# A transformer block on one core: key rotation moved to the long half, query cosine on GpSimd, output transposes moved into the FFN

## The chip, the cores and the metric

The kernel runs on one core of a Trainium2 chip. A core has TensorE (PE, matrix products and transposes), VectorE (DVE), ScalarE (ACT), GpSimd (POOL) and SyncE (SP, which issues DMAs). They share SBUF; the products of TensorE go to PSUM, eight banks of 128 x 512 fp32. The metric is the device time of one execution in microseconds (us); lower is better.

## The reference

One transformer block with adaptive layer norm on 1024 tokens of width 512. Query, key, value and output weights are 4-bit integers with one scale per 128 rows; there are 32 query heads and 8 key/value heads of 128.

```
mod = silu(c) @ wmod                       # 6 rows of 512: sa, ca, ga, sb, cb, gb (ga, gb kept away from 0)
h = layernorm(x) * (1 + ca) + sa
q, k, v = dequant_matmul(h, qw_q / qw_k / qw_v)      # w = (qw - 8) * scale of its 128 rows
q, k = q * cos + rotate_half(q) * sin, k * cos + rotate_half(k) * sin
attn = softmax(causal(q @ k.T / sqrt(128)))          # 4 query heads share a key/value head
x = x + ga * dequant_matmul(attn @ v, qw_o)
h = layernorm(x) * (1 + cb) + sb
x = x + gb * ((silu(h @ W_gate.T) * (h @ W_up.T)) @ W_down.T)      # hidden width 1792
```

## The kernel before

Each engine has its own instruction stream, written by hand; semaphores join them, and nothing reorders a stream. For precision a product's right operand is split into a rounded part (hi, made by ScalarE) and the rest (lo, made by VectorE or GpSimd), so most products are two or three matmuls.

The attention runs over 8 groups (one key/value head with its 4 query heads). A group has 8 units: units 0 to 3 are the four heads on the first 512 queries (the short half), units 4 to 7 the same heads on the second 512 (the long half, with up to 1024 keys). A unit has four tiles of 128 queries, t = 0 to 3, so there are 256 tiles. In iteration n TensorE makes the scores of tile n+1 (L1265 to L1269), transposes the probabilities of tile n-1 (L1278), does a part of probabilities times values for the unit before (L1317 to L1319), a quarter of a later query (L1241, L1242), quarters of the next group's keys and values, and "output blocks" (L1351, L1352): a head's context times 512 columns of the output weights, added up over the 32 heads. There are 256 blocks, four per unit. `block_slots` says in which iterations blocks stand, in which bank, and who adds them: VectorE adds straight from PSUM (`block_sum`, L893), or ScalarE copies (L738) and GpSimd adds (`block_add`, L647). What finds no iteration (13 blocks) is left for the end of the attention (TAIL_BLOCK).

In each iteration VectorE takes the row maximum of the scores (L951), sums a query quarter from PSUM (L910), makes the lo parts of the transposed probabilities in chunks of up to four 128 x 128 pieces (`turn`, L946), and sums output blocks. For rotation SyncE copies the query with its halves swapped; VectorE multiplies the query by the cosine (`q_cos_part`, L923, in the tile t = 1), GpSimd the swapped copy by the sine (L618) and adds the two (L625), ScalarE rounds (L755) and GpSimd makes the rest (L629), all for a query that is used one or two units later. The next group's keys go the same way: swapped copies at t = 0 and L608, L614 (GpSimd) and L927 (VectorE) at t = 1 of units 1 and 2, rounding (L759) and rest (`k_lo_part`) in unit 3 and in unit 0 of the next group. GpSimd also scales the context (L635), makes its lo part (L640) and turns the integer weights into fp32 (L603).

Group 7 has no next keys; VectorE and GpSimd do the second modulation there (L974 and others). At its end follow the second norm of the first 512 tokens (statistics, four transposed pieces that are scaled by `piece_z` and split), the 13 left-over blocks, and `turn_out` (L1386): 16 transposes of the second 512 tokens' output, which is kept with its columns on the partitions, and four copies (L886, L1234).

The FFN phase is a second program part: 28 steps of gate and up products (L1710, L1712) and down products (L1723, L1724), with weight casts by VectorE (L1624, L1628). At its start GpSimd multiplies the second tokens' attention output by the gate (L1584) and adds the input (L1588); their second norm runs beside steps 1 to 10.

Of the kernel before, what the change touches and what calls it, by code (L numbers as in the profile page):

```python
# [23 lines left out]
P = 128  # L24
# [71 lines left out]
def block_slots(g, u, t):  # L96
# [16 lines left out]
def all_blocks():  # L113
# [10 lines left out]
    blocks += [(number, "ACT" if number % 2 else "DVE") for number in range(first, NBLOCKS)]  # L124
# [36 lines left out]
TAIL_BANK = (7, 3, 4, 5, 7, 3, 4, 5, 7, 4, 5, 6, 7)  # L161
# [67 lines left out]
def attention_phase(nc, hT_hi, hT_lo, acc, ident, masks, kT_parts, pT_hi, pT_lo, x, z2, gates, mod_cols, raw,  # L229
# [7 lines left out]
    with ctx:  # L237
# [45 lines left out]
        LAST_OUT = [ps[:, 4, :], ps[:, 5, :], ps[:, 7, :], ps[:, 6, :]]  # L283
# [33 lines left out]
        out_turned, out_scaled, out_copied = sem("out_turned"), sem("out_scaled"), sem("out_copied")  # L317
# [7 lines left out]
        n2_z, n2_hi, n2_lo_even, n2_lo_odd = (sem("n2_" + n) for n in ("z", "hi", "lo_even", "lo_odd"))  # L325
# [157 lines left out]
        def _(sp):  # L483
# [98 lines left out]
        def _(pool):  # L582
# [36 lines left out]

            def q_add(w):  # L620
# [42 lines left out]
            first_piece_lo(pool, 6, n1_lo_even)  # L663
            q_sin_part(0)
# [17 lines left out]
            for n in range(NT):  # L682
# [49 lines left out]
        def _(act):  # L732
# [68 lines left out]

            def root(b):
# [42 lines left out]
            for n in range(NT):  # L845
# [18 lines left out]
                if (u, t) == (3, 1) and g + 1 < NKV:  # L864
                    k_hi(g + 1, 0)
# [14 lines left out]
            for n in range(KT):  # L880
                act.wait_ge(n2_z, n + 1)
                act.copy(hT_hi[:, n, 0:QB], PIECE_Z[n]).then_inc(n2_hi, 1)
            tail_copies(range(NBLOCKS - KT, NBLOCKS))
            for i in (1, 3):
                act.wait_ge(out_turned, TPB + i + 1)
                act.copy(acc[:, TPB + i, :], LAST_OUT[i]).then_inc(out_copied, 1)  # L886

        @block.vector
        def _(dve):
# [29 lines left out]
            def q_cos_part(w):  # L919
                dve.wait_ge(q_sums, (w + 1) * (KT - 1))  # L920
# [911 lines left out]
```

## Time and profile before

| | us |
|---|---|
| median of 3 runs | 1277.89 (1277.29 to 1278.38) |
| the profiled execution | 1280.21 |
| its span, first to last instruction | 1278.4 |
| TensorE busy | 1147.9 |
| VectorE busy | 975.5 |
| GpSimd busy | 719.1 |
| ScalarE busy | 634.7 |

The attention fills about the first 1107 us of the span, the FFN the rest. A steady group takes 126.8 us. TensorE's mean granted clock is 0.971 of the full one. In the rows an idle time stands in brackets with the instruction that ended it; "busy" of TensorE counts modelled ends of pipelined matmuls, which overlap: at full clock a matmul with 512 columns starts 0.23 us after the one before.

### The profile page before, as it was taken

How to read it: one execution, taken by the hardware profiler on the slowest of the kernel's cores; microseconds unless marked ns; L12 is line 12 of the kernel's file. 1: busy time of each engine (PE TensorE's matmuls, PEld its weight loads, DVE VectorE, ACT ScalarE, POOL GpSimd, SP SyncE). 2: the span in 40 equal slices, each digit the busy share in tenths (PEclk: the TensorE clock that was granted, in tenths of full speed). 3: DMA queues.
4: the chain of work that ended last, by engine and by line, in shares of the span. 5: the costliest groups of instructions: out<-in, count | busy, mean ns of one | idle time of the engine just before them, and what ended most of it. 6: DMA issues, size and time to landing. Idle time of an engine off the chain costs nothing. (4 is left out here: it accounts for less than half of the span.)

```text
span 1278.4 us, 19773 instructions
## 1 busy us (share of the span) xinstructions
PE 1147.9 (90%) x6624; PEld 947.8 (74%) x6624; DVE 975.5 (76%) x1619; ACT 634.7 (50%) x1381; POOL 719.1 (56%) x533
## 2 busy tenths in 40 slices
PE   3779999999999999999999999989997799699997
PEld 3457887788778877887788778877875678578786
DVE  6879788877887888778887878788888777654434
ACT  2256456545654575556555655565554454324221
POOL 2568548854875488549754974497456433701100
PEclk9789999999999999999999999999998899799999
DMA  5222212221222122122212221122133110122222
GB/s 206 66 70 81 67 42 59 66 66 43 64 68 61 42 67 75 50 48 70 67 51 51 67 67 50 51 59 75 44 108 106 33 59 12 67 75 74 62 75 90
DMA packets 46270, 84.80 MB, mean 66 GB/s; under 512 B 7308, under 2 KB 7564, under 8 KB 46172
## 3 DMA queue, kind: packets, MB, share of 16 engines
q1 hardware_dynamic: 46172, 83.55, 23.1%
q8 instruction: 55, 0.90, 0.3%
q14 instruction: 43, 0.35, 0.1%
HBM read 60.33 MB, written 2.23 MB: 49 GB/s over the span
## 5 line engine op out<-in xcount | busy, mean ns | idle before, releaser
L772 ACT CAST pT_hi<-ps 128x512 fp32r<-128x512 f32 (+3 forms) x384 | 172.6, 485 | 240.1 <-PE ps L1278 175.6
L946 DVE TENSOR_TENSOR pT_lo<-ps,pT_hi 128x512 fp32r<-128x512 f32 (+3 forms) x384 | 200.9, 551 | 72.7 <-ACT pT_hi L772 68.0
L777 ACT ACTIVATE probs<-ps,neg_max 128x256 f32<-128x256 f32 (+7 forms) x256 | 193.2, 755 | 95.3 <-DVE neg_max L951 94.4
L951 DVE TENSOR_REDUCE neg_max<-ps 128x1 f32<-128x256 f32 (+7 forms) x256 | 190.1, 743 | 32.0 <-PE ps L1269 31.9
L1317 PE MATMUL ps<-pT_hi,v_hi 128*128 128x256 f32 x640 | 194.7, 304 | 7.2 <-ACT o_scaled L738 4.1
L1319 PE MATMUL ps<-pT_hi,v_lo 128*128 128x256 f32 x640 | 180.7, 282 | 0.0
L1318 PE MATMUL ps<-pT_lo,v_hi 128*128 128x256 f32 x640 | 180.5, 282 | 0.0
L893 DVE SCALAR_TENSOR_TENSOR acc<-ps,s_cols,acc 128x512 f32<-128x512 f32 x193 | 141.3, 746 | 45.0 <-PE ps L1352 44.9
L1278 PE MATMUL ps<-ident,probs 128*128 128x128 f32 x1152 | 169.2, 274 | 0.6 <-DVE pT_lo L946 0.5
L1241 PE MATMUL ps<-hT_hi,wq 128*128 128x512 f32 x256 | 124.0, 484 | 45.6 <-DVE q_raw L910 16.6
L640 POOL TENSOR_TENSOR ctx_lo<-ctx_full,ctx_hi 128x512 fp32r<-128x512 f32 x63 | 94.7, 1503 | 113.5 <-ACT ctx_hi L795 113.5
L910 DVE SCALAR_TENSOR_TENSOR q_raw<-ps,s_cols,q_raw 128x512 f32<-128x512 f32 x192 | 142.3, 741 | 11.5 <-PE ps L1242 10.9
L1278 PEld LDWEIGHTS ps<-ident,probs 128*128 128x128 f32 x1152 | 133.6, 141 | 18.9 <-issue 1.7
L1265 PE MATMUL ps<-kT_hi,qT_hi 128*128 128x512 f32 (+2 forms) x384 | 136.8, 356 | 1.3 <-DVE v_raw L916 1.3
L1351 PE MATMUL ps<-ctx_hi,wo 128*128 128x512 f32 x256 | 110.3, 431 | 29.2 <-DVE q_raw L910 18.7
L1266 PE MATMUL ps<-kT_lo,qT_hi 128*128 128x512 f32 (+2 forms) x384 | 135.5, 353 | 0.0
L1267 PE MATMUL ps<-kT_hi,qT_lo 128*128 128x512 f32 (+2 forms) x384 | 135.5, 353 | 0.0
L629 POOL TENSOR_TENSOR qT_lo<-roped,qT_hi 128x512 fp32r<-128x512 f32 x64 | 83.1, 1298 | 88.1 <-ACT qT_hi L755 88.0
L1317 PEld LDWEIGHTS ps<-pT_hi,v_hi 128*128 128x128 f32 x640 | 121.8, 190 | 13.4 <-issue 12.0
L635 POOL TENSOR_TENSOR ctx_full<-ctx_full,z 128x512 f32<-128x512 f32 x63 | 81.1, 1288 | 87.9 <-ACT ctx_full L784 87.3
L1318 PEld LDWEIGHTS ps<-pT_lo,v_hi 128*128 128x128 f32 x640 | 122.0, 191 | 1.3
L1319 PEld LDWEIGHTS ps<-pT_hi,v_lo 128*128 128x128 f32 x640 | 121.7, 190 | 0.0
(193 smaller groups left out, 2536.9 us busy)
## 6 DMA issues: line engine op xcount, KB each, us to landing
w_int<-in_wjobs SPq DMA_DIRECT2D x80, 256.0 KB, 2.6
gates<-q_raw SPq DMA_DIRECT2D x128, 128.0 KB, 2.3
z<-r_scratch SPq DMA_DIRECT2D x63, 256.0 KB, 3.4
raw<-in_ffn SPq DMA_DIRECT2D x28, 384.0 KB, 3.0
k_sined<-k_raw SPq DMA_DIRECT2D x32, 128.0 KB, 2.3
pT_hi_place<-in_x SPq DMA_DIRECT2D x3, 1024.0 KB, 10.1
out<-acc SPq DMA_DIRECT2D x8, 256.0 KB, 3.0
ctx_hi_place<-in_wmod SPq DMA_DIRECT2D x1, 1024.0 KB, 5.5
```

The costliest lines, as they stand in the source:

```text
L772: act.copy(turned_parts(n, j0, nj)[0], chunk_view(n, c, nj)).then_inc(turn_hi, 1)
L777: act.activation(probs_view(n), scores_view(n), ACT.Exp, bias=neg_max[:, n % 2:n % 2 + 1], scale=-1.0, accum_out=row_sum[:, unit % 2, t:t ...
L893: dve.scalar_tensor_tensor(out=out_sums(k), in0=bank, scalar=out_scale(k), in1=out_sums(k), op0=ALU.mult, op1=ALU.add).then_inc(block_summ ...
L910: dve.scalar_tensor_tensor(out=q_raw[:, w % 2, :], in0=bank, scalar=q_scale(w, kt), in1=q_raw[:, w % 2, :], op0=ALU.mult, op1=ALU.add).the ...
L946: dve.tensor_tensor(lo, chunk_view(n, c, nj), f32(hi), ALU.subtract).then_inc(turn_lo, 1)
L951: dve.tensor_reduce(neg_max[:, n % 2:n % 2 + 1], view, AX.XY if len(view.shape) == 3 else AX.X, ALU.min).then_inc(min_ready, 1)
L1265: pe.matmul(out, qT_hi[:, unit % 2, q], kT_hi[:, c], start=True, stop=False)
L1266: pe.matmul(out, qT_hi[:, unit % 2, q], kT_lo[:, c], start=False, stop=False)
L1278: mm = pe.transpose(bank[:, j * P:(j + 1) * P], probs[:, n % 2, (j0 + j) * P:(j0 + j + 1) * P], ident[:, :])
L1317: pe.matmul(CTX[:, c], v_hi[:, j, :], pT_hi[:, at, c], start=(j == 0), stop=False)
L1318: pe.matmul(CTX[:, c], v_hi[:, j, :], pT_lo[:, at, c], start=False, stop=False)
L1319: mm = pe.matmul(CTX[:, c], v_lo[:, j, :], pT_hi[:, at, c], start=False, stop=(j == tiles - 1))
```

## The change

The computed result is the same. What moves:

1. The rotation of the next group's keys leaves units 1 to 3 (short half) for units 4 to 6 (long half): copies at t = 0 of units 4 and 6, products and sum at t = 3 of units 4 and 6, the first half's rounding in unit 5.
2. The query's product by the cosine goes from VectorE (t = 1) to GpSimd (t = 2, just ahead of the product by the sine).
3. VectorE sums the output blocks of the iteration before between the two chunks of `turn`, not behind both; at t = 3 of the long half the block in the context's bank comes ahead of the other.
4. In group 7 units 4 and 6 get two blocks in each iteration, as unit 5 had, and the last iteration two; 8 blocks are left for the end in place of 13, and ScalarE copies three of them.
5. Two of the second norm's statistics of the first tokens come ahead, and two of the four pieces are scaled by ScalarE (`piece_z`).
6. `turn_out` of the second tokens goes into the FFN, eight transposes behind step 1 and eight behind step 2. VectorE multiplies them by the gate as it reads them from PSUM, which takes the place of four copies and of L1584 on GpSimd. The second norm of these tokens moves two steps on, the transposes of that norm one.

```
@@ block_slots
-        return {1: [("PROJ", "DVE")] * 2, 3: [("PROJ", "DVE")]}.get(t, [])
+        return {1: [("PROJ", "DVE")] * 2, 3: [("PROJ", "DVE")] * 2}.get(t, [])
     if t == 3:
-        return [("PROJ", "DVE"), ("CTX", "DVE")]
-    more = t == 2 or (g + 1 == NKV and u == UNITS - 3)
+        return [("CTX", "DVE"), ("PROJ", "DVE")]
+    more = t == 2 or g + 1 == NKV
@@ SyncE
-                if t == 0 and u in (1, 2) and g + 1 < NKV:
-                    k_swap(g + 1, u - 1)
+                if t == 0 and u in (4, 6) and g + 1 < NKV:
+                    k_swap(g + 1, u // 2 - 2)
@@ GpSimd
+            def q_cos_part(w):
+                pool.wait_ge(q_sums, (w + 1) * (KT - 1))
+                if w:
+                    pool.wait_ge(q_roped, w)
+                pool.tensor_tensor(cosed, q_raw[:, w % 2, :], cosT[:, q_columns(w)], ALU.mult).then_inc(q_cos, 1)
...
                 if t == 2 and unit + 2 < NU:
+                    q_cos_part(unit + 2)
                     q_sin_part(unit + 2)
                     q_add(unit + 2)
-                if t == 1 and u in (1, 2) and g + 1 < NKV:
-                    k_sin_part(g + 1, u - 1)
-                    k_add(g + 1, u - 1)
+                if t == 3 and u in (4, 6) and g + 1 < NKV:
+                    k_sin_part(g + 1, u // 2 - 2)
+                    k_add(g + 1, u // 2 - 2)
@@ ScalarE
-                if (u, t) == (3, 1) and g + 1 < NKV:
+                if (u, t) == (5, 1) and g + 1 < NKV:
                     k_hi(g + 1, 0)
@@ VectorE
-                    turn(n - 2)
+                    turn(n - 2, 0, 1)
+                    for k, bank, engine in BLOCKS_AT.get(n - 1, ()):
+                        if engine == "DVE":
+                            block_sum(k, BANKS[bank])
+                    turn(n - 2, 1, 2)
...
-                for k, bank, engine in BLOCKS_AT.get(n - 1, ()):
-                    if engine == "DVE":
-                        block_sum(k, BANKS[bank])
...
-                if t == 1 and unit + 2 < NU:
-                    q_cos_part(unit + 2)
-                if t == 1 and u in (1, 2) and g + 1 < NKV:
-                    k_cos_part(g + 1, u - 1)
-                if (u, t) == (3, 2) and g + 1 < NKV:
+                if t == 3 and u in (4, 6) and g + 1 < NKV:
+                    k_cos_part(g + 1, u // 2 - 2)
+                if (u, t) == (5, 3) and g + 1 < NKV:
                     k_lo_part(g + 1, 0)
@@ TensorE, end of the attention
-            for i in range(TPB):
-                turn_out(TPB + i, LAST_OUT[i])
@@ FFN, GpSimd
-                pool.tensor_tensor(x[:, i, :], x[:, i, :], gates[:, 0, :], ALU.mult).then_inc(residual_scaled, 1)
@@ FFN, VectorE (second_norm)
+                if m in OUT_AFTER:
+                    p = OUT_AFTER.index(m)
+                    dve.wait_ge(out_turned, p + 1)
+                    for k in range(2):
+                        dve.tensor_tensor(x[:, TPB + 2 * p + k, :], out_bank(p, k), gates[:, 0, :],
+                                          ALU.mult).then_inc(residual_scaled, 1)
@@ FFN, TensorE
+            def turn_out(p):
+                wait_slot(SLOTS.index(("out", p)))
+                for k in range(2):
+                    i = 2 * p + k
+                    for block in range(KT):
+                        mm = pe.transpose(out_bank(p, k)[:, block * P:(block + 1) * P],
+                                          x[:, ST + block, i * P:(i + 1) * P], ident[:, :])
+                mm.then_inc(out_turned, 1)
```

Three places show what the streams look like. First VectorE in tiles 1 and 2 of unit 4 of a steady group, before; `neg_max` is the row maximum, `acc` an output block's sum, `gates<-q_raw,cosT` the cosine product and `q_raw` a query quarter's sum:

```order
L951 TENSOR_REDUCE neg_max<-ps 128x1
L946 TENSOR_TENSOR pT_lo<-ps,pT_hi 128x4x128
L893 SCALAR_TENSOR_TENSOR acc<-ps,s_cols,acc 128x512
L923 TENSOR_TENSOR gates<-q_raw,cosT 128x512
L951 TENSOR_REDUCE neg_max<-ps 128x1
L910 SCALAR_TENSOR_TENSOR q_raw<-ps,s_cols,q_raw 128x512
L946 TENSOR_TENSOR pT_lo<-ps,pT_hi 128x4x128
L946 TENSOR_TENSOR pT_lo<-ps,pT_hi 128x128
L893 SCALAR_TENSOR_TENSOR acc<-ps,s_cols,acc 128x512
```

The same place of the changed kernel, whose lines are some ten numbers higher:

```order
L963 TENSOR_REDUCE neg_max<-ps 128x1
L958 TENSOR_TENSOR pT_lo<-ps,pT_hi 128x4x128
L911 SCALAR_TENSOR_TENSOR acc<-ps,s_cols,acc 128x512
L963 TENSOR_REDUCE neg_max<-ps 128x1
L928 SCALAR_TENSOR_TENSOR q_raw<-ps,s_cols,q_raw 128x512
L958 TENSOR_TENSOR pT_lo<-ps,pT_hi 128x4x128
L911 SCALAR_TENSOR_TENSOR acc<-ps,s_cols,acc 128x512
L958 TENSOR_TENSOR pT_lo<-ps,pT_hi 128x128
```

The cosine product is gone from between the block sum and the next row maximum, and the second block sum stands between the two chunks.

Second GpSimd in unit 2 before, where the next keys' product and sum (L608, L614) stand between the rest of a query (L629) and the rest of a context (L640):

```order
L629 TENSOR_TENSOR qT_lo<-roped,qT_hi 128x512
L608 TENSOR_TENSOR k_sined<-k_sined,sinT 128x512
L614 TENSOR_TENSOR k_raw<-k_raw,k_sined 128x512
L640 TENSOR_TENSOR ctx_lo<-ctx_full,ctx_hi 128x512
L603 TENSOR_SCALAR wk<-w_int 128x512
L618 TENSOR_TENSOR gates<-gates,sinT 128x512
L625 TENSOR_TENSOR roped<-gates 128x512
```

And GpSimd at the end of a unit of the long half in which keys are rotated, with the start of the next unit, in the changed kernel:

```order
L624 TENSOR_TENSOR gates<-q_raw,cosT 128x512
L618 TENSOR_TENSOR gates<-gates,sinT 128x512
L631 TENSOR_TENSOR roped<-gates 128x512
L608 TENSOR_TENSOR k_sined<-k_sined,sinT 128x512
L614 TENSOR_TENSOR k_raw<-k_raw,k_sined 128x512
L603 TENSOR_SCALAR wv<-w_int 128x512
L641 TENSOR_TENSOR ctx_full<-ctx_full,z 128x512
L635 TENSOR_TENSOR qT_lo<-roped,qT_hi 128x512
```

The query's cosine product (L624) stands ahead of the one by the sine, and the keys follow the query's sum, ahead of a weight cast and the next context's scaling (L641).

Third GpSimd from the end of the attention into the FFN, before (the branches are the change of program part):

```order
L647 TENSOR_TENSOR acc<-acc,o_scaled 128x512 x5
L480 TENSOR_TENSOR hT_lo<-probs,hT_hi 128x512 x2
L647 TENSOR_TENSOR acc<-acc,o_scaled 128x512 x2
L237 UNCONDITIONAL_BRANCH
L1581 UNCONDITIONAL_BRANCH
L1584 TENSOR_TENSOR acc<-acc,gates 128x512
L1588 TENSOR_TENSOR acc<-acc,pT_hi_place 128x512
```

and after:

```order
L653 TENSOR_TENSOR acc<-acc,o_scaled 128x512 x2
L480 TENSOR_TENSOR hT_lo<-probs,hT_hi 128x512 x2
L653 TENSOR_TENSOR acc<-acc,o_scaled 128x512
L237 UNCONDITIONAL_BRANCH
L1589 UNCONDITIONAL_BRANCH
L1595 TENSOR_TENSOR acc<-acc,pT_hi_place 128x512 x4
```

Four of the block additions and the products by the gate are gone from GpSimd's stream there.

## Rows read from the trace of the kernel before

**Rows 1.** The page, part 1: busy time, share of the span, instructions.

```profile
PE 1147.9 (90%) x6624; PEld 947.8 (74%) x6624; DVE 975.5 (76%) x1619; ACT 634.7 (50%) x1381; POOL 719.1 (56%) x533
```

**Rows 2.** Windows: length, busy PE, PEld, DVE, ACT, POOL (instructions), granted clock, DMA.

```profile
460.00:472.20 12.20, 10.88 (x66) 8.75 (x64) 10.82 (x19) 7.85 (x21) 11.34 (x10) 1.00 0.25 65
472.20:485.00 12.80, 12.00 (x70) 9.34 (x69) 10.28 (x20) 9.18 (x24) 12.48 (x10) 1.00 0.23 63
485.00:501.40 16.40, 14.33 (x86) 11.66 (x84) 13.59 (x20) 9.81 (x20) 15.83 (x12) 1.00 0.30 82
...
610.40:628.20 17.80, 15.62 (x86) 12.61 (x84) 13.68 (x20) 9.81 (x20) 17.15 (x13) 0.90 0.29 76
619.30:623.00 3.70, 3.62 (x10) 2.62 (x11) 1.72 (x5) 0.50 (x2) 3.54 (x4) 0.59 0.05 17
...
1120.00:1240.00 120.00, 118.37 (x521) 96.31 (x522) 56.30 (x107) 33.58 (x53) 10.28 (x8) 1.00 0.24 73
```

**Rows 3.** Waits, whole span: engine, line, ended by: total, times, longest.

```profile
PE ps L1351 <- DVE q_raw L910: 18.7, 30, 1.9
PE ps L1241 <- DVE q_raw L910: 16.6, 18, 3.9
```

**Rows 4.** Timeline of VectorE, group 3, unit 4: start, length, instruction, idle before.

```profile
489.99 0.74 DVE L893 SCALAR_TENSOR_TENSOR acc<-ps,s_cols,acc 128x512 f32<-128x512 f32 x1
490.65 1.61 DVE L923 TENSOR_TENSOR gates<-q_raw,cosT 128x512 f32<-128x512 f32 x1
492.19 1.08 DVE L951 TENSOR_REDUCE neg_max<-ps 128x1 f32<-128x896 f32 x1
```

**Rows 5.** Timeline of TensorE at the same place.

```profile
491.42 0.71 PE L1278 MATMUL ps<-ident,probs 128*128 128x128 f32 x5
493.98 0.50 PE L1351 MATMUL ps<-ctx_hi,wo 128*128 128x512 f32 x1 [1.85 <-DVE q_raw L910]
```

**Rows 6.** Timeline of VectorE, group 3, unit 2.

```profile
466.13 1.17 DVE L923 TENSOR_TENSOR gates<-q_raw,cosT 128x512 f32<-128x512 f32 x1
467.22 1.77 DVE L927 TENSOR_TENSOR k_raw<-k_raw,cosT 128x512 f32<-128x512 f32 x1
```

**Rows 7.** Timeline of TensorE at the same place.

```profile
470.37 0.50 PE L1241 MATMUL ps<-hT_hi,wq 128*128 128x512 f32 x1 [0.88 <-DVE q_raw L910]
```

**Rows 8.** Timeline of ScalarE, group 3, unit 3.

```profile
476.01 0.62 ACT L755 CAST qT_hi<-roped 128x512 fp32r<-128x512 f32 x1 [0.67 <-POOL roped L625]
```

**Rows 9.** Timeline of GpSimd, group 3, units 2 and 4.

```profile
466.70 1.74 POOL L608 TENSOR_TENSOR k_sined<-k_sined,sinT 128x512 f32<-128x512 f32 x1
...
493.35 1.28 POOL L629 TENSOR_TENSOR qT_lo<-roped,qT_hi 128x512 fp32r<-128x512 f32 x1
```

**Rows 10.** Timeline of TensorE at the start of group 3.

```profile
436.68 0.36 PE L1317 MATMUL ps<-pT_hi,v_hi 128*128 128x256 f32 x1 [0.43 <-DVE acc L893]
```

**Rows 11.** Timeline of VectorE, group 3, end of unit 4 and unit 5.

```profile
500.50 0.75 DVE L893 SCALAR_TENSOR_TENSOR acc<-ps,s_cols,acc 128x512 f32<-128x512 f32 x1 [0.82 <-PE ps L1352]
...
509.11 0.68 DVE L923 TENSOR_TENSOR gates<-q_raw,cosT 128x512 f32<-128x512 f32 x1
```

**Rows 12.** Groups by line and form: count, busy us, mean ns, idle before.

```profile
L927 DVE TENSOR_TENSOR k_raw<-k_raw,cosT 128x512 f32<-128x512 f32 x16 | 24.4, 1528 | 1.7 <-DMA k_sined<-k_raw 1.7
L618 POOL TENSOR_TENSOR gates<-gates,sinT 128x512 f32<-128x512 f32 x64 | 84.3, 1317 | 9.3 <-DMA gates<-q_raw 5.7
```

**Rows 13.** Waits of TensorE in units 5 and 6 of group 7.

```profile
PE ps L1351 <- DVE acc L893: 2.9, 2, 1.8
```

**Rows 14.** Timeline of TensorE, end of the attention and start of the FFN.

```profile
1103.36 3.65 PE L1386 MATMUL ps<-ident,acc 128*128 128x128 f32 x16 [5.38 <-POOL acc L647]
1109.79 0.80 PE L1710 MATMUL ffn_ps<-hT_hi,ffn_w_gu 128*128 128x512 f32 x1 [2.78 <-DVE ffn_w_gu L1624]
```

**Rows 15.** Timeline of VectorE there.

```profile
1107.94 3.47 DVE L1624 CAST ffn_w_gu<-raw 128x1024 fp32r<-128x1024 f16 x2 [1.06 <-PEq L237]
```

**Rows 16.** Timeline of TensorE in the FFN: eight transposes of the second norm.

```profile
1172.98 1.04 PE L1736 MATMUL ffn_ps<-ident,pT_lo_place 128*128 128x128 f32 x8
```

More of the change, by code:

```diff
@@ L123, in all_blocks @@
     first = len(blocks)
-    blocks += [(number, "ACT" if number % 2 else "DVE") for number in range(first, NBLOCKS)]
+    blocks += [(number, "ACT" if number in (NBLOCKS - 7, NBLOCKS - 5, NBLOCKS - 3) else "DVE") for number in range(first, NBLOCKS)]
     return blocks, at, first
@@ L324, in attention_phase @@
             sem("n2_" + n) for n in ("stats", "aggr", "var", "std", "rstd", "xn", "turned"))
-        n2_z, n2_hi, n2_lo_even, n2_lo_odd = (sem("n2_" + n) for n in ("z", "hi", "lo_even", "lo_odd"))
+        n2_z_even, n2_z_odd, n2_hi, n2_lo_even, n2_lo_odd = (
+            sem("n2_" + n) for n in ("z_even", "z_odd", "hi", "lo_even", "lo_odd"))
         block = ctx.enter_context(nc.Block())
@@ L879, in _ @@
             tail_copies(range(TAIL_BLOCK, NBLOCKS - KT))
-            for n in range(KT):
-                act.wait_ge(n2_z, n + 1)
-                act.copy(hT_hi[:, n, 0:QB], PIECE_Z[n]).then_inc(n2_hi, 1)
+            piece_hi(0)
+            piece_z(1)
+            piece_hi(1)
+            piece_hi(2)
+            piece_z(3)
+            piece_hi(3)
             tail_copies(range(NBLOCKS - KT, NBLOCKS))
-            for i in (1, 3):
-                act.wait_ge(out_turned, TPB + i + 1)
-                act.copy(acc[:, TPB + i, :], LAST_OUT[i]).then_inc(out_copied, 1)
         @block.vector
@@ L940, in v_lo_part, with turn @@
                     .then_inc(v_lo_done, 1)
-            def turn(n):
-                for c, (j0, nj) in enumerate(chunks_of(n)):
+            def turn(n, first=0, last=2):
+                for c, (j0, nj) in list(enumerate(chunks_of(n)))[first:last]:
                     hi, lo = turned_parts(n, j0, nj)
@@ L1468, in _ @@
                 parts = pv_parts(n)
-                between = len(parts) > 1 and len(blocks) > 1
+                between = len(parts) > 0 and len(blocks) > 1
                 for k, (side, j0, j1) in enumerate(parts):
-                    if k and between:
+                    if between and k == len(parts) - 1:
                         out_block_at(n, blocks[0][0], blocks[0][1])
@@ L1510, in _ @@
                 tail_block(k)
-            for i in range(TPB):
-                turn_out(TPB + i, LAST_OUT[i])
 STEPS = NB * MT
-TURN_AFTER = (9, 10)
+TURN_AFTER = (10, 11)
+OUT_AFTER = (1, 2)
 def slot_uses():
@@ L1523, in slot_uses @@
         uses.append(("step", m))
+        if m in OUT_AFTER:
+            uses.append(("out", OUT_AFTER.index(m)))
         if m in TURN_AFTER:
@@ L1566, in piece, with out_bank @@
             return ps[:, 2 * slot_of("turn", n // 2) + n % 2, :]
+        def out_bank(p, k):
+            return ps[:, 2 * slot_of("out", p) + k, :]
         @block.sync
@@ L1697, in wait_slot @@
                     pe.wait_ge(product, number + 1)
+                elif kind == "out":
+                    pe.wait_ge(residual_scaled, 2 * number + 2)
                 else:
@@ L1741, in _ @@
                     turn(number)
+                elif kind == "out":
+                    turn_out(number)
                 else:
```

66 lines of the change are left out of this document (32 added, 34 removed).

## The prediction

> **What bounds the kernel now.** I read the busy shares first: TensorE is busy for 90% of the span, VectorE for 76%, GpSimd for 56% [rows 1]. Then stretches of the program [rows 2]. In the FFN TensorE is busy for 118.4 of 120 us, so nothing that VectorE or GpSimd does there counts; in the attention it is busy for only 14.3 of 16.4 us in one unit and for 10.9 of 12.2 in another. The attention is a train of small waits of TensorE, and a change is worth what it takes off those. The list of waits says for what: 18.7 us at the first matmul of an output block (L1351) and 16.6 us at that of a query quarter (L1241), both for VectorE's sum of a query quarter, L910 [rows 3]. VectorE is not the bound by its share; it is late in certain iterations, because an elementwise product stands ahead of the sum. The timelines show which. "Unit" is one head with 512 queries, u counts the eight units of a group (0 to 3 short, 4 to 7 long) and t its four tiles. Groups 1 to 6 run alike, and I take one and multiply.
>
> **Query cosine off VectorE, unit 4.** VectorE ends a block sum (L893) at 490.73, runs the cosine product L923 for 1.61 us, and starts the row maximum (L951) at 492.19; only then comes L910 [rows 4]. TensorE, done with its transposes, which stand behind the scores and start at 491.42, idles 1.85 us for that sum [rows 5]. Without L923 the maximum starts between 490.73, where VectorE is free, and 491.42, where the scores are surely there: 0.8 to 1.5 us earlier. I take 1.1: 1.1 x 6 = **-6.6 us**. What is late next is the maximum itself, 1.08 us, which stays, so some 0.8 us of the wait remains.
> In four of the six groups the wait has a second price. Unit 4 takes 17.8 us there against 16.4 in the group traced above, and the stretch behind the wait has a granted clock of 0.59, nearer to the lower level, 1.2 GHz, than to 2.4 [rows 2]; ahead of it TensorE had idled. If a wait of 0.8 us no longer brings this, 17.8 - 16.4 = 1.4 is saved four times: **-5.8** with the fractions. The bounds are 0 and that; I take all of it, since the same 1.85 us left two of the groups undisturbed, and half of it leaves more room.
>
> **Query and key cosine off VectorE, unit 2.** L923 (1.17) and the keys' L927 (1.77) stand in a row ahead of the maximum [rows 6], and TensorE idles 0.88 for the sum behind it [rows 7]. With 2.8 us gone, all of it goes: 0.9 x 6 = **-5.4**. In unit 1 the other half of the keys is rotated in the same way. What is left of the 16.6 us [rows 3] after unit 2 is 11.2 over the whole program; I give unit 1 a fifth of that: -0.4 x 6 = **-2.4**, bounds 0 and -5. The keys' swapped copies, two DMAs on SyncE's queue, move with them, three tiles ahead of their use, and wait for nobody.
> **Unit 3.** ScalarE idles 0.67 us for the rotated query (L625 on GpSimd) before it can round it [rows 8], because GpSimd is full: a unit earlier the keys' product (L608, 1.74 us) [rows 9] and their sum (of L618's kind, 1.3) ran ahead of it. These 3.0 us leave. I take the 0.67 as the late part: -0.7 x 6 = **-4.2**, bounds 0 and -6, since the query's cosine product, 1.3 us, comes onto the same engine.
> **Group boundary.** The first left part of a context (L1317) waits 0.43 for a block sum [rows 10]. Now the context's block comes ahead of the other, and its sum between the two chunks of a turn instead of behind them: -0.5 x 6 = **-3.0**, bounds -1 and -5.
>
> **What the long half pays.** There the keys' two products (L927) and a rounding of the keys come onto VectorE, 0.68 us each alone, the price of L923 while GpSimd idles; ahead of a block sum VectorE idles 0.82 [rows 11]. Alone they are half hidden: +0.4 a group. But L927 averages 1.53 us where it stood, beside GpSimd's work [rows 12]. If both products take that, 2 x 0.85 more: +2.1 a group. Over seven groups the ends are +2.8 and +15; I take **+6**, nearer the low end, because GpSimd has idle time in units 5 to 7. The new GpSimd sum of the keys waits for VectorE's product, with a weight cast and the next context's scaling queued behind it; the cast is for a weight used a unit later, and covers that.
> **GpSimd's side.** The query's product costs it about 1.32 us, as L618 does [rows 12], where VectorE alone takes 0.68. That is 64 products, some 84 us more on an engine that is 56% busy. I price it at nothing on the path while its deadlines hold: the rounding rest of the next query, L629, runs at 493.35 for a unit that begins at 501.4 [rows 2, 9], and is done at 494.6, so 6.8 us lie between. Units 2 to 4 are where it is full; see the second rival.
>
> Two notes of the Trainium skill bear on this. VectorE's block sum reads PSUM and one SBUF tile and took 0.74 us with GpSimd at work, while L923 and L927, with two SBUF tiles, took 1.61 and 1.77 there against 0.68 alone [rows 4, 6, 11]. The Trainium skill, SBUF — State Buffer, "Who interferes with whom", states this: a VectorE instruction with two SBUF inputs contends with GpSimd's reads, one with at most one does not; the trace agrees. By it the contended end, +15 in place of +6, would be the one for the long half, and the time 1261. The other speaks against the change: the Trainium skill, Perfetto Trace Analysis, "Optimizing Scalar/DVE Operations", warns that offloading between these two engines may not help, as they share a port. By it the -6.6 and -5.4 would not come, and the time would be 1264; the rows show the product itself as the thing that is late, and the instructions that stay on VectorE in those places mostly read PSUM.
>
> **Group 0 and group 7.** Group 0 runs without output blocks ahead, and its start waits on weights: -1.5, bounds 0 and -3. In group 7's short half VectorE also does the second modulation's sums; four products of at least 0.68 leave: -2.2, bounds 0 and -8. In its long half, five output blocks move from the end into units 4 and 6 and the last unit; two blocks in one iteration cost 2.9 us of waiting for a block sum in unit 5 [rows 13]. Four of the moved blocks bring 4 x 0.46 = 1.85 us of matmuls into two units, with 0 to 2.9 of waiting in each: +1.8 to +7.7. The earlier block sum helps: **+4.5**. At the end they free nothing, since TensorE waits there for the second norm of the first tokens. VectorE takes two of that norm's statistics earlier and hands two of its four scalings to ScalarE; I count that at nothing, inside the bounds of the next part.
> **The end of the attention.** TensorE idles 5.38 us before the 16 transposes of the output (L1386), these take 3.65, and then it idles 2.78 until the FFN's first matmul: 11.8 us from its last output block [rows 14]. Now the transposes are gone from there. What remains: VectorE's last sum and rounding rest (1.4 us, estimated from rows of the same kind), 1.06 of change of program part and a cast [rows 15], together 3.9 to 5.0: -7.3. The transposes come into the FFN, where TensorE is full, at the price of eight there, 1.04 [rows 16]: +2.1. VectorE's four products by the gate are covered by the FFN, where it is busy for 56 of 120 us. Net **-5.2**, bounds -8 and -3.
>
> **Sum.** -6.6 -5.8 -5.4 -2.4 -4.2 -3.0 -1.5 -2.2 -5.2 = -36.3; +6 +4.5 = +10.5; together -25.8. The profiled execution took 1280.2 (span 1278.4), which gives 1254.4; the median of the runs lies 2.3 below it: **1252**.
>
> **Rivals.** First, the waits are handed on: what follows L910, ScalarE's rounding and copies, ends them next. If only unit 2, unit 4 with its clock, and the end gain, and the long half pays the contended 15: -5.4 -6.6 -5.8 -5.2 +15 +4.5 = -3.5, that is 1274; with half of that contention -11, 1267. For it: the average of L927 is more than twice the price alone. Against: in units 2 and 4 nothing but VectorE is late, and GpSimd has gaps in the long half.
> Second, slower than before: **GpSimd becomes the bound** in units 2 to 4. It is busy there for 11.3 + 12.5 + 15.8 = 39.6 of 41.4 us [rows 2]. Three cosine products add 4.0; the keys take 3.0 out of unit 2 and put 3.0 into unit 4: 43.6, while TensorE now wants these units in 41.4 - 0.9 - 0.7 - 1.1 = 38.7. So GpSimd is 5 us late by the end of unit 4. If its queue holds up the scores of unit 5 by all of that, seven times, 35 us come back: 1287. It decides once the lag passes the 6.8 us that L629 has now, or a smaller slack of the context's rounding; from 3.7 us a group on, handed on in full, the kernel is slower. For it: GpSimd has hardly an idle moment in unit 4. Against: L629 of unit 5 stands ahead of the work added in unit 4, so its lag is that of unit 3 alone, 2 us, and in unit 5 the queue drains.
> Third, the change does more than the sum: the keys' products are hidden in the long half, and group 7's short half gains 8 in place of 2.2: -25.8 - 6 - 5.8 = -37.6, that is 1240.
> Fourth, the cosine product doesn't leave the path at all, since GpSimd's rotated query comes later by as much as VectorE is freed: then only the end is gained, 1273 to 1277.
>
> **How the numbers follow.** The sum, 1244 to 1262: 0.55. Waits handed on, 1262 to 1275, mostly below 1270: 0.18. More than the sum, 1234 to 1244: 0.12. Only the end, 1270 to 1279: 0.06. GpSimd the bound, 1281 to 1290: 0.09. The range 1236 to 1270 takes in the first and most of the next two, about 0.8. A measurement can tell some 0.2%, 2.6 us, from no change; the last two cases and the upper end of the second give it 0.05: faster 0.86, same 0.05, slower 0.09.
>
> **What would show it.** Right: in unit 4 the row maximum directly behind the block sum and TensorE's idle below 1 us at that output block; unit 4 at the same length in all groups; no wait for L910 in unit 2; between the last output block and the FFN's first matmul under 5.5 us. Wrong: GpSimd busy without a break past the end of unit 5 with ScalarE waiting for it; row maxima in units 5 and 7 late behind a 1.5 us key product; two blocks of group 7 with waits of 2 us in each unit.

## The result, and the profile after

| | before | after |
|---|---|---|
| median, us | 1278.14 (1277.29 to 1280.91, 4 runs) | 1251.08 (1247.15 to 1252.48, 4 runs) |
| ratio, 95% interval | | 0.9779 (0.9763 to 0.9794) |
| the profiled execution, us | 1280.21 | 1247.15 |
| its span, us | 1278.4 | 1245.3 |

The change gains 27.1 us by the medians; 1252 was forecast. The profiled executions lie farther apart, 33.1 us of span: of the changed kernel it is the fastest of the four, of the kernel before one of the slower. So the trace overstates the gain by some 6 us; unit 4 and the FFN's start, below, may hold a part of them.

The page of the changed kernel, part 1, against [rows 1]:

```profile
PE 1127.1 (91%) x6624; PEld 939.0 (75%) x6624; DVE 916.5 (74%) x1559; ACT 633.1 (51%) x1377; POOL 767.9 (62%) x589
```

GpSimd has 49 us more, not 84: the cosine products bring 84, but four block additions and four products by the gate are gone and the rounding rests of the context (L646) average 1.30 us where they took 1.50.

The windows of one steady group, units 2 to 6, and one of the FFN's start, against [rows 2] (length, busy PE, PEld, DVE, ACT, POOL, granted clock, DMA):

```profile
449.00:459.50 10.50, 10.26 (x66) 8.66 (x64) 7.84 (x17) 7.75 (x20) 9.65 (x9) 1.00 0.26 66
459.50:470.90 11.40, 11.16 (x70) 9.30 (x69) 8.28 (x17) 8.49 (x21) 11.16 (x10) 1.00 0.26 67
470.90:486.10 15.20, 14.20 (x83) 11.57 (x82) 12.06 (x19) 9.65 (x20) 14.72 (x12) 1.00 0.34 97
486.10:505.60 19.50, 18.49 (x119) 15.61 (x118) 15.77 (x25) 10.26 (x21) 16.65 (x13) 1.00 0.25 77
505.60:524.80 19.20, 18.37 (x119) 15.56 (x118) 15.48 (x25) 9.62 (x20) 9.76 (x8) 1.00 0.18 47
...
1078.20:1084.40 6.20, 6.16 (x26) 5.02 (x27) 2.42 (x5) 1.76 (x3) 0.00 (x0) 1.00 0.21 63
```

Units 2 to 4 took 12.2, 12.8 and 16.4 or 17.8 us; they take 10.5, 11.4 and 15.2, and TensorE is busy nearly throughout in the first two. GpSimd is too: 9.65 of 10.5, 11.16 of 11.4, 14.72 of 15.2 us.

At the output block of unit 4 TensorE idles 0.77 us where it idled 1.85 [rows 5], since the row maximum now stands directly behind the block sum. TensorE, then VectorE:

```profile
477.30 0.71 PE L1283 MATMUL ps<-ident,probs 128*128 128x128 f32 x5
478.78 0.50 PE L1356 MATMUL ps<-ctx_hi,wo 128*128 128x512 f32 x1 [0.77 <-DVE q_raw L928]
```

```profile
475.87 0.74 DVE L911 SCALAR_TENSOR_TENSOR acc<-ps,s_cols,acc 128x512 f32<-128x512 f32 x1
476.98 1.09 DVE L963 TENSOR_REDUCE neg_max<-ps 128x1 f32<-128x896 f32 x1 [0.36 <-PE ps L1274]
477.98 0.74 DVE L928 SCALAR_TENSOR_TENSOR q_raw<-ps,s_cols,q_raw 128x512 f32<-128x512 f32 x1
```

At the group's start there is a wait that the kernel before did not have, in the timeline of TensorE, and VectorE's two sums that it waits behind:

```profile
424.23 0.63 PE L1283 MATMUL ps<-ident,probs 128*128 128x128 f32 x4
425.92 0.66 PE L1283 MATMUL ps<-ident,probs 128*128 128x128 f32 x4 [1.06 <-DVE pT_lo L958]
```

```profile
423.39 0.69 DVE L958 TENSOR_TENSOR pT_lo<-ps,pT_hi 128x512 fp32r<-128x512 f32 x1 [0.36 <-ACT pT_hi L781]
424.00 1.40 DVE L911 SCALAR_TENSOR_TENSOR acc<-ps,s_cols,acc 128x512 f32<-128x512 f32 x2
425.32 0.55 DVE L958 TENSOR_TENSOR pT_lo<-ps,pT_hi 128x384 fp32r<-128x384 f32 x1
```

TensorE's second four transposes want the bank that the second chunk is read from, and that chunk stands behind 1.40 us of block sums. The wait comes once in each of groups 1 to 7.

In the long half the keys' product stands ahead of the row maximum and takes 1.22 us in unit 4's last iteration; TensorE idles 0.82 at the next output block. VectorE, then TensorE:

```profile
486.30 1.22 DVE L939 TENSOR_TENSOR k_raw<-k_raw,cosT 128x512 f32<-128x512 f32 x1
487.44 0.81 DVE L963 TENSOR_REDUCE neg_max<-ps 128x1 f32<-128x640 f32 x1
488.18 0.73 DVE L928 SCALAR_TENSOR_TENSOR q_raw<-ps,s_cols,q_raw 128x512 f32<-128x512 f32 x1
```

```profile
488.96 0.50 PE L1356 MATMUL ps<-ctx_hi,wo 128*128 128x512 f32 x1 [0.82 <-DVE q_raw L928]
```

At the end TensorE idles 3.54 us between the last output block and the FFN's first matmul, against 11.8 with the transposes [rows 14]:

```profile
1074.30 0.40 PE L1357 MATMUL ps<-ctx_lo,wo 128*128 128x512 f32 x1
1078.24 0.49 PE L1725 MATMUL ffn_ps<-hT_hi,ffn_w_gu 128*128 128x512 f32 x1 [3.54 <-DVE ffn_w_gu L1631]
```

### The profile page after: what moved, and what is told of

The parts are those of the page before. It is cut to its first block and busy times, and to the rows that moved or that the text cites. A ratio compares the mean times of both kernels' runs of the same rounds, so it can differ in the third digit from the quotient of the medians.

```text
span 1245.3 us, 19759 instructions
## 1 busy us (share of the span) xinstructions
PE 1127.1 (91%) x6624; PEld 939.0 (75%) x6624; DVE 916.5 (74%) x1559; ACT 633.1 (51%) x1377; POOL 767.9 (62%) x589
## 5 line engine op out<-in xcount | busy, mean ns | idle before, releaser
L958 DVE TENSOR_TENSOR pT_lo<-ps,pT_hi 128x512 fp32r<-128x512 f32 (+3 forms) x384 | 210.8, 551 | 72.9 <-ACT pT_hi L781 71.5
L911 DVE SCALAR_TENSOR_TENSOR acc<-ps,s_cols,acc 128x512 f32<-128x512 f32 x197 | 144.2, 745 | 68.2 <-PE ps L1357 67.9
L928 DVE SCALAR_TENSOR_TENSOR q_raw<-ps,s_cols,q_raw 128x512 f32<-128x512 f32 x192 | 142.7, 743 | 16.7 <-PE ps L1247 16.0
L646 POOL TENSOR_TENSOR ctx_lo<-ctx_full,ctx_hi 128x512 fp32r<-128x512 f32 x63 | 82.1, 1302 | 102.8 <-ACT ctx_hi L804 101.8
L1356 PE MATMUL ps<-ctx_hi,wo 128*128 128x512 f32 x256 | 110.6, 432 | 31.4 <-DVE q_raw L928 18.7
L641 POOL TENSOR_TENSOR ctx_full<-ctx_full,z 128x512 f32<-128x512 f32 x63 | 81.2, 1289 | 54.5 <-ACT ctx_full L793 53.4
```

The source lines that it names most:

```text
L911: dve.scalar_tensor_tensor(out=out_sums(k), in0=bank, scalar=out_scale(k), in1=out_sums(k), op0=ALU.mult, op1=ALU.add).then_inc(block_summ ...
L928: dve.scalar_tensor_tensor(out=q_raw[:, w % 2, :], in0=bank, scalar=q_scale(w, kt), in1=q_raw[:, w % 2, :], op0=ALU.mult, op1=ALU.add).the ...
L958: dve.tensor_tensor(lo, chunk_view(n, c, nj), f32(hi), ALU.subtract).then_inc(turn_lo, 1)
```

## The experiments

All medians stand against the same kernel before, whose median was 1277.4 to 1277.7 us in these comparisons, from 4 to 10 executions of each run. "E1" and so on number the runs.

**E1, the cosine product back on VectorE.**

```
@@ GpSimd, t == 2
-                    q_cos_part(unit + 2)
@@ VectorE, end of the iteration
+                if t == 1 and unit + 2 < NU:
+                    q_cos_part(unit + 2)
```

> The changed kernel (1251.1 us) with the query's cosine product back on VectorE, all else as changed. Theory: the product itself was what came late in unit 4. Then unit 4 pays its 1.1 us a group again, and the clock behind the wait in some groups (up to 12.2 us together), while unit 2, where the keys' product stays away, pays next to nothing: 1260 to 1266. Rival: what counted was that the keys' work left the short half, and the cosine product may stand on either engine: 1250 to 1255.

Measured: 1276.3 us, ratio 0.9990 (0.9978 to 1.0002). The cosine product is worth 25 us in the changed kernel, twice what unit 4 was to pay. The windows of units 3, 4 and 6 show where:

```profile
466.70:479.10 12.40, 11.35 (x70) 9.35 (x69) 9.34 (x18) 8.45 (x21) 12.07 (x10) 1.00 0.34 99
479.10:495.30 16.20, 14.29 (x84) 11.59 (x83) 13.28 (x20) 9.71 (x20) 13.44 (x10) 1.00 0.25 67
514.40:534.40 20.00, 18.40 (x119) 15.54 (x118) 16.71 (x26) 9.62 (x20) 8.78 (x7) 1.00 0.15 41
```

Unit 3 is 1.0 us longer than with the cosine on GpSimd, unit 4 0.9 to 1.0, unit 6 0.8, and unit 7, not shown, 0.8. There the product takes 1.15 to 1.44 us on VectorE, and most of that arrives at the end. Units 0 to 2 are as long as in the changed kernel, and unit 5 is 0.3 us shorter in four of the six steady groups and 0.8 longer in two. In unit 3 TensorE waits 0.8 us for a query quarter's sum ahead of another quarter (L1247), where the changed kernel has no such wait. TensorE's waits for that sum at an output block, group 3, in E1:

```profile
PE ps L1357 <- DVE q_raw L919: 5.0, 7, 1.7
```

and in the changed kernel:

```profile
PE ps L1356 <- DVE q_raw L928: 2.5, 4, 0.8
```

Unit 4's wait is 1.7 us again, but unit 4 takes 16.2 us in all six steady groups, so the price by the clock did not come back with it. Both theories fall in size: the product counts, and in more places than unit 4.

**E2, the keys back in units 1 to 3.**

```
@@ SyncE, GpSimd, VectorE
-  u in (4, 6): copies at t == 0, products and sum at t == 3
+  u in (1, 2): copies at t == 0, products and sum at t == 1
@@ ScalarE k_hi(g + 1, 0), VectorE k_lo_part(g + 1, 0)
-  (u, t) == (5, 1), (5, 3)
+  (u, t) == (3, 1), (3, 2)
```

> The changed kernel with the keys' rotation back in units 1 to 3 and the query's cosine product on GpSimd. Theory: the short half pays again in units 1 to 3 on both engines, GpSimd above all, which has no room there for 3.0 us more (10.1, 9.7 and 11.2 us busy of 11.8, 10.5 and 11.4): 2 to 4 us a group, and the long half gets back the 1.1 us a group that it pays: 1258 to 1272. Rival: the keys' place matters little once the cosine product is off VectorE: 1244 to 1253.

Measured: 1274.68 us, ratio 0.9975 (0.9965 to 0.9986); slower than either theory had it. Unit 3, its window:

```profile
471.10:488.20 17.10, 13.07 (x70) 10.42 (x69) 10.58 (x19) 9.06 (x24) 16.69 (x14) 0.90 0.22 59
```

It takes 17.1 us against 11.4, and GpSimd is busy for 16.7 of them. ScalarE and TensorE there:

```profile
478.45 0.62 ACT L764 CAST qT_hi<-roped 128x512 fp32r<-128x512 f32 x1 [4.24 <-POOL roped L631]
...
479.91 0.69 ACT L754 ACTIVATE q_raw<-ps,s_cols 128x512 f32<-128x512 f32 x1
```

```profile
480.65 0.50 PE L1246 MATMUL ps<-hT_hi,wq 128*128 128x512 f32 x1 [3.70 <-ACT q_raw L754]
```

ScalarE takes its work in order: for 4.24 us it waits to round the rotated query that GpSimd has not added up yet (L631), and behind that stands its copy of another query's first quarter (L754), for whose bank TensorE waits 3.70 us. This is the rival of the bound on GpSimd, in the unit where its work is thickest, but by another way than the prediction had: through ScalarE's queue, not through L629. Not all of the 5.7 us is the wait: in the 3.4 us behind it the granted clock is 0.63, and over unit 3 it is 0.80 to 0.90 in five of the six steady groups. The long half is faster than in the changed kernel, 18.6, 18.7 and 18.0 us in units 5 to 7 against 19.4, 19.2 and 18.2: in the changed kernel the keys cost it 1.5 us a group.

**E7, the cosine product twice on GpSimd.**

```
+                pool.tensor_tensor(cosed, q_raw[:, w % 2, :], cosT[:, q_columns(w)], ALU.mult).then_inc(q_cos_once, 1)
+                pool.wait_ge(q_cos_once, w + 1)
                 pool.tensor_tensor(cosed, q_raw[:, w % 2, :], cosT[:, q_columns(w)], ALU.mult).then_inc(q_cos, 1)
```

> The changed kernel with the query's cosine product made twice in a row on GpSimd (the second writes what the first wrote), so 64 more instructions of 1.3 us, some 84 us. It measures GpSimd's slack. Theory: the deadlines hold; units 2 to 4 run up a lag of some 2.3 us, which unit 5 takes in: 1251 to 1258. Rival, GpSimd at its bound in units 1 to 4: 1.3 us each in four units of seven groups come through, 1280 to 1290.

Measured: 1274.17 us, ratio 0.9962 (0.9945 to 0.9978), 23 us more than the changed kernel: of 84 us more on GpSimd over a quarter arrives at the end. The theory that the deadlines hold fell, and the rival's 1280 was not reached. The places are units 3 and 4, 1.0 and 1.8 us longer in the steady groups. ScalarE in unit 3:

```profile
474.12 0.62 ACT L767 CAST qT_hi<-roped 128x512 fp32r<-128x512 f32 x1 [1.18 <-POOL roped L634]
...
475.59 0.69 ACT L757 ACTIVATE q_raw<-ps,s_cols 128x512 f32<-128x512 f32 x1
```

In the changed kernel ScalarE does not wait ahead of that rounding, but the room is small. GpSimd's sum, then the rounding on ScalarE:

```profile
460.34 1.30 POOL L631 TENSOR_TENSOR roped<-gates 128x512 f32<-128x512 f32 x1
462.30 0.65 ACT L764 CAST qT_hi<-roped 128x512 fp32r<-128x512 f32 x1
```

The sum ends 0.66 us before the rounding starts. With one product more in each unit ScalarE waits 1.18 us there and 2.09 in unit 4, where TensorE waits 1.6 us at an output block for a copy of that kind.

**E5, the output's transposes in the FFN, alone, on the kernel before.**

```
@@ TensorE, end of the attention
-            for i in range(TPB):
-                turn_out(TPB + i, LAST_OUT[i])
@@ FFN: turn_out, second_norm, TURN_AFTER as in the changed kernel
```

> The kernel before (1278.1 us) with one part of the change alone: the 16 transposes of the second tokens' output made in the FFN. Theory by the terms of the sum: 7.3 us gone between the last output block and the FFN's first matmul, 2.1 paid in the FFN: 1271 to 1274; with a full clock at the FFN's start, as in the changed kernel's trace (1.00 against 0.59 in the first 6 us), 3 us more: 1268 to 1271. Rival: the end waits for the last block sums anyway and gains only the transposes' own time: 1275 to 1278.

Measured: 1273.82 us, ratio 0.9964 (0.9951 to 0.9977): 3.8 us, a little less than the -5.2 of the sum. TensorE idles 6.15 us there, not 3.54, and the FFN starts with matmuls 0.43 us apart, as before:

```profile
1101.89 0.79 PE L1715 MATMUL ffn_ps<-hT_hi,ffn_w_gu 128*128 128x512 f32 x1 [6.15 <-DVE ffn_w_gu L1621]
1102.48 0.63 PE L1717 MATMUL ffn_ps<-hT_lo,ffn_w_gu 128*128 128x512 f32 x1
1102.91 0.63 PE L1715 MATMUL ffn_ps<-hT_hi,ffn_w_gu 128*128 128x512 f32 x1
```

The FFN takes 169.0 us from its first matmul to the end of the span, against 167.1 in the changed kernel, whose start runs at the full clock (last section). What else the changed kernel gains here should come from the other edits at the end, among them the blocks' engines and the pieces on ScalarE; that is not shown, since these were not tried one by one.

**E3, the block sums behind both chunks everywhere.**

```
-                    turn(n - 2, 0, 1)
-                    (block sums)
-                    turn(n - 2, 1, 2)
+                    turn(n - 2)
...
+                (block sums)
```

> The changed kernel with the block sums behind both chunks of a turn, as before, all else as changed. The change's trace has a new wait of 1.06 us in unit 0, tile 1, for the second chunk, which stands behind two sums. Theory: with the sums behind, this wait goes and the old 0.43 returns, and the long half's waits for block sums grow by 0.2 to 0.3 three times a group: 1248 to 1254. Rival, as the prediction had it: the order is worth 3 us and more at the group's boundary: 1254 to 1258.

Measured: 1257.05 us, ratio 0.9848 (0.9823 to 0.9873): 6 us slower. The rival's time, but not for its reason: unit 0 is 1.0 us shorter, so the order loses at the boundary, and units 5 to 7 are 0.4 to 0.7 us longer each, so there, where the working counted nothing, the changed kernel's order gains 1.8 us a group.

**E4, behind both chunks only in a group's first iteration.**

```
+                    cut = 2 if (u, t) == (0, 0) else 1
+                    turn(n - 2, 0, cut)
                     (block sums)
+                    turn(n - 2, cut, 2)
```

> The changed kernel with the block sums behind both chunks in the first iteration of a group only, where the new wait of 1.06 us stands. Theory: the wait falls to the 0.4 us of before, 0.6 in seven groups: 1246 to 1248. Rival: the wait goes to the context's part that needs those sums, and nothing is won: 1250 to 1253.

Measured: 1243.79 us, ratio 0.9734 (0.9716 to 0.9753): 7.3 us faster than the changed kernel, about the wait of 1.06 in seven groups (7.4), and faster than either theory had it. In unit 0 of group 3 the wait is gone and the old 0.43 at L1317 has not come back. The new wait was a loss of its own.

**E6, group 7's blocks as before.**

```
-    more = t == 2 or g + 1 == NKV
+    more = t == 2 or (g + 1 == NKV and u == UNITS - 3)
```

(with one block in the last iteration and 13 left for the end)

> The changed kernel with group 7's blocks as before: two in each iteration in unit 5 alone, one in the last iteration, 13 left for the end. Theory: units 4 and 6 of group 7 lose 6.9 us together, and the end pays less than 3 for five more blocks, because it waits for the second norm anyway: 1244 to 1248. Rival: the end pays for them what the units saved, since its matmuls run beside idle times: 1250 to 1256.

Measured: 1241.89 us, ratio 0.9719 (0.9704 to 0.9733): 9.2 us faster than the changed kernel. Units 4 to 6 of group 7 and the end up to the FFN, in E6 and then in the changed kernel:

```profile
970.90:987.40 16.50, 14.59 (x85) 11.74 (x84) 14.19 (x22) 9.42 (x19) 10.69 (x9) 1.00 0.17 49
987.40:1009.70 22.30, 19.49 (x117) 16.35 (x116) 14.87 (x24) 9.25 (x19) 10.22 (x9) 0.92 0.22 72
1009.70:1026.00 16.30, 15.87 (x110) 13.94 (x108) 12.54 (x21) 9.36 (x19) 3.76 (x4) 1.00 0.07 17
1026.10:1072.40 46.30, 35.27 (x221) 29.66 (x220) 35.88 (x62) 22.40 (x40) 21.45 (x18) 0.93 0.13 46
```

```profile
970.90:992.20 21.30, 17.18 (x87) 13.27 (x86) 15.79 (x24) 9.41 (x19) 10.51 (x9) 0.92 0.14 38
992.20:1013.00 20.80, 17.99 (x117) 15.21 (x116) 14.87 (x24) 9.25 (x19) 10.32 (x9) 1.00 0.26 77
1013.00:1033.20 20.20, 17.32 (x115) 14.87 (x114) 14.13 (x23) 9.24 (x19) 3.86 (x4) 1.00 0.04 14
1033.20:1078.20 45.00, 32.31 (x213) 28.11 (x211) 34.75 (x61) 20.24 (x37) 17.31 (x15) 0.92 0.14 48
```

The two units save 4.8 and 3.9 us, unit 5 loses 1.5, and the end takes only 1.3 us longer with five blocks more: 5.9 us by these windows. The whole traces lie only 4.3 us apart, since E6's FFN takes 168.7 us against 167.1; what makes up the rest of the medians' 9.2 is not shown. That the blocks free little at the end held: five of them bring back 1.3 us.

**E8, the keys ahead of the block sums.** The keys' two products and the rounding rest, at the same iterations of the long half, behind the first chunk.

```
                     turn(n - 2, 0, 1)
+                    if t == 3 and u in (4, 6) and g + 1 < NKV:
+                        k_cos_part(g + 1, u // 2 - 2)
+                    if (u, t) == (5, 3) and g + 1 < NKV:
+                        k_lo_part(g + 1, 0)
```

> The changed kernel with the keys' product and rounding rest on VectorE at the same three iterations of the long half, but behind the first chunk of the turn and ahead of the block sums, where VectorE idles 0.2 to 1.1 us for TensorE's blocks, in place of the iteration's end ahead of the row maximum. Theory: they are hidden there, and TensorE's waits in the first tiles of units 5 and 6 (0.99 and 0.80 us) fall to the 0.44 of unit 7: 0.9 us a group, 1244 to 1247. Rival: VectorE is late by the same amount wherever they stand: 1250 to 1253.

Measured: 1250.14 us, ratio 0.9777 (0.9755 to 0.9798), no different from the changed kernel. Both theories hold in part: units 5, 6 and 7 are 0.8, 0.3 and 0.2 us shorter, and unit 4 is 1.1 longer, where TensorE now waits for the block sum:

```profile
PE ps L1356 <- DVE acc L911: 1.2, 1, 1.2
```

**E11, the context's block second at t = 3, as before.**

```
-        return [("CTX", "DVE"), ("PROJ", "DVE")]
+        return [("PROJ", "DVE"), ("CTX", "DVE")]
```

> The changed kernel with the order of the two blocks at t = 3 of the long half as before, the one in the shared bank ahead of the context's. Theory: TensorE waits again for the query quarter's sum at the first of them, 0.44 us in three or four units of eight groups, and the group's boundary loses its gain: 1258 to 1268. Rival, as the working had it for the long half: what the block no longer waits, the next query quarter waits: 1250 to 1254.

Measured: 1254.83 us, ratio 0.9824 (0.9809 to 0.9838): the order of the two blocks is worth 3.7 us, between the two theories. Units 5 to 7 are 0.2 us longer each, and unit 0 as long as in the changed kernel.

**E9 and E10, the best of these together.** E9 is the changed kernel with the edits of E4 and E6; E10 is E9 with the edit of E8 for units 5 and 6 only, unit 4's product left where it was.

> The changed kernel with two edits that each made it faster alone: the sums behind both chunks in a group's first iteration (7.3 us less), and group 7's blocks as before (9.2 less). Theory: they touch different places and add up: 1233 to 1237. Rival: part of both was the same wait at the start of group 7 or at the end: 1238 to 1242.

> The kernel of the run e9_cut_old, with the keys' product of unit 6 and the rounding rest of unit 5 ahead of the block sums, and the product of unit 4 left at the iteration's end, where moving it cost 1.07 us in unit 4. Theory: units 6 and 7 gain 0.35 and 0.2 us in seven groups, 3 to 5 us in all: 1229 to 1233. Rival: unit 5 keeps its loss and the rest moves on as in the run where all three were moved, 0.2 a group: 1233 to 1237.

Measured: E9 1235.96 us, ratio 0.9675 (0.9659 to 0.9691); E10 1231.52 us, ratio 0.9640 (0.9626 to 0.9655). The two edits of E9 add up to 15.1 of 16.5 us, and 4.4 more come with the keys; both runs lie in their first range. E10 is faster than both kernels, by 46 us and by 19.6 us. Its page, part 1:

```profile
PE 1128.8 (92%) x6624; PEld 941.8 (77%) x6624; DVE 919.2 (75%) x1556; ACT 635.2 (52%) x1380; POOL 774.9 (63%) x592
```

## Why the prediction was right, and which of its steps were not

The total came within 1 us of the median, and the terms did not; that it came so near is luck. From the two traces, by unit, in us of the span:

| step | predicted | trace |
|---|---|---|
| unit 4, the wait and the clock, groups 1 to 6 | -12.4 | -12.2 |
| unit 2 | -5.4 | -9.9 |
| unit 1 | -2.4 | -4.0 |
| unit 3 | -4.2 | -8.9 |
| group boundary (unit 0) | -3.0 | +2.0 |
| units 5 to 7, groups 0 to 6 | +6 | +7.6 |
| group 0, up to unit 5 | -1.5 | -1.9 |
| group 7, units 0 to 3 | -2.2 | -4.2 |
| group 7, units 4 to 6 | +4.5 | +6.9 |
| the end and the FFN | -5.2 | -8.3 |
| sum | -25.8 | -32.9 |

Six gains came out larger than forecast, by 16.3 us together, and four places came out worse, by 9.2. By the traces the sum is off by 7.1 us; the medians, which lie 6 us closer together than the traces, hide it.

*Unit 4* came as the prediction put it, the remaining wait too: 0.8 us forecast, 0.77 in the trace. All six steady groups have the same length there, as the prediction wanted to see. But the second price, -5.8, is a matter of the execution: in the profiled execution of E5, whose attention is that of before, unit 4 takes 17.8 or 17.9 us in two of the six groups, not in four. Part of the 6 us by which the traces overstate the gain may lie here; how much was not measured.

*Units 1 to 3* were mis-sized. The gains are nearly twice the sum's, because only the waits at VectorE's sum and ScalarE's 0.67 us were priced. By the starts of TensorE's matmuls, against the distance that they have at full clock (0.23 us for 512 columns), unit 2 of group 3 had stalls of 0.26, 0.51 and 1.04 us and unit 3 of 0.51, 0.30, 0.46 and 0.20; one of 0.4 is left in each, for ScalarE. The short ones, which no row of the prediction showed, went too. Nor do the gains in units 1 and 2 need both products to leave VectorE, as the step had it: in the steady groups units 0 to 2 last as long in E1 and in E2 as in the changed kernel, to 0.1 us, so either move alone brings them. Unit 3 is the one of the three that needs both, as shown below.

*The boundary* failed in sign. The step "the first left part waits 0.43 for a block sum; now its sum stands between the two chunks: -0.5 x 6" left out who waits for the second chunk. The trace shows TensorE idle for 1.06 us for it, and E4, which puts the sums of that one iteration back behind both chunks, gains 7.3 us.

*The long half* held in sign and size as a total, 1.1 us a group net, but not in what it is made of. E2 shows 1.5 for the keys, of which the rest of the change gives back 0.4. By E3 and E11 units 5 to 7 would be 1.8 and 0.6 us a group longer without the new orders of sums and blocks, which the sum had put at nothing there.

*GpSimd's side* was the step nearest to failing, and its reason failed. "Its deadlines hold: 6.8 us lie between" the end of L629 and the unit that needs it. The deadline is another one: ScalarE's rounding of the rotated query, which stands ahead of a copy on ScalarE's queue. [rows 8] had shown it, 0.67 us late already, and it was read as a gain and not as the measure of GpSimd's slack. E7 spends that slack: 1.3 us more a unit cost 23 us. In units 2 to 4 of the changed kernel no row of GpSimd's timeline shows idle time, from 449.6 to 488.7, so it is on its bound there, though ScalarE does not wait for it, and the second rival was nearer than 0.09 made it. The rival's working also put the keys' 3.0 us into unit 4. They run from 486.9 on, in unit 5, and the windows of units 2 to 4 hold 35.5 us of GpSimd's work in place of the rival's 43.6.

That also says why the change works. With the rest of the change in place, either half alone gives next to nothing: with the cosine on VectorE (E1) 1276.3, with the keys in the short half (E2) 1274.7, of which E5 explains 3.8 us. These totals hold the losses of E4 and E6 too, and the rest without either half was not run, so they don't prove it. Unit 3 does, which E3, E6, E8 and E11 leave as long as it is in the changed kernel: 12.8 us before, 12.4 with the keys moved alone (E1), 17.1 with the cosine moved alone (E2), 11.4 with both. The keys' 3.0 us must leave GpSimd in units 1 and 2 so that the cosine's 1.3 per unit find room there, and the cosine must leave VectorE so that the keys find room in the long half. The sum of the prediction had them as independent terms.

*Group 7* was as forecast in sign: the blocks moved into units 4 and 6 cost 6.9 us by the traces, inside the bounds of +1.8 to +7.7, and freed 1.3 us at the end (E6). By E6's medians their move costs 9.2 net, which is above the bounds. The sign of a miss that the prediction named is there: at an output block TensorE waits 2.36, 2.06 and 2.06 us for a block sum in units 4, 5 and 6.

*The end*: the wait came out shorter than the -7.3 had it, 3.54 us against the 3.9 to 5.0 that were to remain, which is -8.3. The FFN, where +2.1 was priced for the transposes, became 1.5 us shorter, since it starts at the full clock, below. The last unit and the left-over blocks, which the sum had at nothing, took 1.4 us longer.

Of the two notes, the one on two SBUF inputs (the Trainium skill, SBUF — State Buffer, "Who interferes with whom") agrees with the trace: L939 takes 1.22 us beside GpSimd's sum and 0.68 in unit 6, where GpSimd is idle. The contended end, +15, did not come, since half of the keys' products fall where GpSimd waits for them: L939 averages 0.95 us against 1.53 before.

One reading behind that price was not right: the 0.68 us of L923 in unit 5 [rows 11] is not the price while GpSimd idles. GpSimd's next instruction starts 0.05 us behind it, and that one pays:

```profile
509.16 1.77 POOL L640 TENSOR_TENSOR ctx_lo<-ctx_full,ctx_hi 128x512 fp32r<-128x512 f32 x1 [2.90 <-ACT ctx_hi L795]
```

In the kernel before, all 23 of VectorE's cosine products that started ahead of the GpSimd instruction they overlapped took 0.7 us. L640 took 1.7 or 1.8 us in 23 of the 25 cases where such a product was under way as it started, and 1.3 or 1.4 us in 33 of the other 38. With the product off VectorE the same instruction, L646, averages 1.30 us in place of 1.50, which gives GpSimd back 12.6 us.

The warning against offloading between these two engines (the Trainium skill, Perfetto Trace Analysis, "Optimizing Scalar/DVE Operations") did not decide here. What E7 shows as the limit of the offload is GpSimd's own time: 1.31 us for the product, and 0.66 us of slack in unit 3 for a second one.

Open are two things: how the gap of 6 us between the medians' and the traces' difference splits over the places where the clock falls; and whether E1's 0.8 us in units 6 and 7 would go with another place for the product, which was not tried.

## What to carry to other kernels

Two edits that each fill a gap the other empties have no price of their own: cost them together, and test each alone before believing in either. An engine's slack is measured at the first engine that takes its results in order, with what stands behind in that queue, not at the last user. When an instruction is moved ahead of another, ask who waits for the other: a sum put between two chunks took a wait from one place and made a longer one a few instructions on.

## What was not expected of the hardware

The FFN's start shows the clock. Before, its first 6.2 us have a granted clock of 0.59, nearer to 1.2 than to 2.4 GHz, after 11.8 us in which TensorE did only the 16 transposes:

```profile
1109.80:1116.00 6.20, 6.20 (x17) 4.96 (x18) 3.03 (x2) 0.00 (x0) 6.04 (x5) 0.59 0.23 63
```

After, with 3.54 us idle ahead, the same stretch runs at 1.00 (the last window of the changed kernel above) with 26 matmuls in place of 17. The FFN, with 16 transposes more, takes 167.1 us against 168.6 from its first matmul to the end of the span.

In the traces of the other runs the same stretch goes one way or the other. E3 and E8 idle 3.51 and 3.49 us ahead of it, start at 1.00 and need 167.0 us for the FFN. E1, E2, E4, E6, E7, E9, E10 and E11 idle 3.71 to 5.06 us, start at 0.68 to 0.72 and need 168.6 to 168.9. E5, after 6.15 us, starts at 0.64 and needs 169.0. Each is a single trace, and the changed kernel's is from its fastest execution, so the 1.5 us at the FFN may be a part of what that trace overstates.

The lengthening of unit 4 came after waits of 1.85 us in some groups and executions and not in others, nor after E1's 1.7 us in six groups. A lowered clock also came after E2's wait in unit 3, 3.70 us in group 3, in five of the six steady groups.
